# Splitting keys and queries of the last two row groups for all heads at once, with transfers inside SBUF

**Profile.** The page is one execution under the profiler, slowest core; times in us unless marked ns, Lnnn a source line. Parts: engine busy times, 40 slices in busy tenths (PEclk is TensorE's granted clock), DMA queues, the critical chain, the costliest instruction groups (busy, mean ns, idle before and its releaser), DMA issues.

```text
span 218.6 us, 4057 instructions; the slowest of 8 cores (214.7 to 218.6 us)
## 1 busy us (share of the span) xinstructions
PE 202.1 (92%) x1357; PEld 119.9 (55%) x1357; DVE 153.4 (70%) x441; ACT 111.9 (51%) x235; POOL 41.2 (19%) x41
## 2 busy tenths in 40 slices
PE   6599999948999999999999999999999999999970
PEld 2254344624546556576564785768467776676540
DVE  2638963835678871479888888898658877996734
ACT  8932022132881235983258845799365768442111
POOL 3014320010000000030000307560487830000000
PEclk9999999999999999999999999999599999999998
DMA  5899999999999993993000000000000000000000
GB/s 178 244 294 333 338 346 237 241 341 343 334 296 233 321 336 87 278 306 96 3 0 1 0 9 12 4 0 0 3 0 3 1 3 0 1 4 15 0 0 12
DMA packets 12292, 28.72 MB, mean 131 GB/s; under 512 B 1392, under 2 KB 3824, under 8 KB 12272
## 3 DMA queue, kind: packets, MB, share of 16 engines
q1 hardware_dynamic: 12272, 28.46, 42.5%
HBM read 28.19 MB, written 0.26 MB: 130 GB/s over the span
## 4 chain that ended last, share of the span: by engine, by line
PE 66%; SPq 13%; DMA 8%; DVE 6%; issue 3%; ACT 3%; DVEq 0%; ACTq 0%
PE bank_A L1318 18%; SPq L813 8%; DMA blocks<-adj_turned 8%; PE bank_O L1431 5%; PE bank_A L1397 3%; PE bank_S L1418 3%; PE bank_A L1418 3%; PE bank_S L1397 3%; SPq L805 3%; PE bank_O L1447 3%; PE bank_E L1418 2%; PE bank_E L1332 2%; DVE probs L782 2%; PE bank_S L1369 2%; PE bank_S L1364 1%
## 5 line engine op out<-in xcount | busy, mean ns | idle before, releaser
L1318 PE MATMUL bank_A<-blocks,xn 128*128 128x512 f32 x128 | 60.6, 597 | 2.5 <-DVE xn L899 2.2
L1318 PEld LDWEIGHTS bank_A<-blocks,xn 128*128 128x128 f32 x128 | 22.8, 190 | 23.7 <-issue 21.2
L782 POOL TENSOR_TENSOR probs<-probs 128x768 f32<-128x768 f32 (+3 forms) x12 | 18.5, 1551 | 86.1 <-PE bank_O L1431 85.5
L970 DVE TENSOR_REDUCE chunk_max<-bank_A 128x1 f32<-128x512 f32 (+1 forms) x31 | 19.9, 650 | 4.9 <-PE bank_A L1397 4.7
L970 DVE TENSOR_REDUCE chunk_max<-bank_S 128x1 f32<-128x512 f32 (+1 forms) x32 | 19.0, 602 | 5.3 <-PE bank_S L1397 5.0
L921 DVE CUSTOM_DVE_ANT_0 strips<-strips,blocks 128x512 f32<-128x512 f32 (+3 forms) x24 | 15.5, 652 | 6.0 <-DMA strips<-adj_rows 5.9
L1201 ACT ACTIVATE keys<-bank_S 32x512 fp32r<-32x512 f32 x32 | 18.8, 588 | 0.8 <-PE bank_S L1369 0.2
L921 DVE CUSTOM_DVE_ANT_0 probs<-probs,blocks 128x512 f32<-128x512 f32 (+3 forms) x16 | 10.0, 639 | 12.7 <-DMA probs<-adj_rows 12.7
L957 DVE TENSOR_TENSOR keys<-bank_S,keys 32x512 fp32r<-32x512 f32 x16 | 11.0, 686 | 8.6 <-ACT keys L1201 8.3
L782 POOL TENSOR_TENSOR blocks<-blocks 128x1024 f32<-128x1024 f32 x6 | 14.2, 2377 | 11.2 <-PE bank_O L1431 10.5
L1397 PE MATMUL bank_S<-keys,queries 96*128 96x512 f32 (+1 forms) x32 | 14.8, 462 | 0.0
(11 more groups left out here) (286 smaller groups left out, 395.7 us busy)
## 6 DMA issues: line engine op xcount, KB each, us to landing
blocks<-adj_turned SPq DMA_DIRECT2D x32, 512.0 KB, 13.9
strips<-adj_rows SPq DMA_DIRECT2D x15, 256.0 KB, 13.9
probs<-adj_rows SPq DMA_DIRECT2D x13, 256.0 KB, 15.3
x<-x_tokens SPq DMA_DIRECT2D x4, 256.0 KB, 8.5
pack<-weights SPq DMA_DIRECT2D x1, 837.5 KB, 17.2
strips<-adj_rows SPq DMA_DIRECT2D x3, 192.0 KB, 9.1
strips<-adj_rows SPq DMA_DIRECT2D x3, 128.0 KB, 8.7
pack<-weights SPq DMA_DIRECT2D x1, 320.0 KB, 10.2
```

What stands on the lines that cost most here:

```text
L782: last = engine.tensor_tensor(total, total, prob_view(other, strip, many), ALU.add)
L970: dve.reduce_max(chunk_max[:, g, 2 * h + half, c:c + 1], bank_of("chunk", i)[:, 0:cols], AX).then_inc(s["cmax"], 1)
L1318: last = pe.matmul(bank[:], xn[:, first + j, :], blocks[:, n % BLOCK_RING, j, :], start=i == 0 and j == 0, stop=i == BLOCKS - 1 and j == B ...
```

**Starting point.**

| | us |
|---|---|
| median of 3 runs | 224.5 (224.45 to 225.31) |
| profiled execution, its own time | 220.37 |
| its span, slowest core | 218.6 (cores 214.7 to 218.6) |
| PE busy | 202.1 (92%) |
| DVE busy | 153.4 (70%) |
| ACT busy | 111.9 (51%) |
| POOL busy | 41.2 (19%) |

**Computes.**

```python
x = x + gnn(layernorm(x), edge_features=adj, adj=adj)        # adj is 2048 x 2048
sx = einsum('bsh,ndh->bnsd', layernorm(x), hl_w) + hl_b      # nh = 4, d = 32
q = einsum('bnsd,neod->bneso', sx, wq)                       # ne = 4
k = einsum('bnsd,nod->bnso', sx, wk)
v = einsum('bnsd,nod->bnso', sx, wv)
scores = einsum('bnesd,bntd->bnest', q, k) * d ** 0.5 + causal
att = softmax(scores, axis=-1)
qkv = einsum('bnest,bntd->bnesd', att, v)
...  # gate over ne, layernorm, two 32 x 32 layers, layernorm, gate over heads
```

**Patch.** For row groups 2 and 3 the weights of keys and queries are reordered once by GpSimd (`by_row`), so that the projection's row is feature by head instead of head by feature. ScalarE then copies the high part of all 128 rows once, VectorE makes the low part once, both into slots of the strip ring that are free only after the last column sum of every group; and three transfers for keys and three for queries carry the parts inside SBUF to the three bands. Chunks wait for the transfers. Groups 0 and 1 are as before. RANKS and BUMPS, the constants by which the scheduler orders tasks, are all new, so every engine's order changes. Cut to its core:

```diff
+STACKED = (2, 3)
+STAGE_SLOTS = {2: 0, 3: 3}
...
-    "warm": (60.98, -105.65, 211.11, -129.23), "key_ones": (31.1, -91.37, 122.75, 317.48), "masks": (-88.61, 1, 1, 1),
...
-        add(("keys", g), "PE", (4 * GW, 0.05), [("sxT", g)], claim="ANY")
-        add(("queries", g), "PE", (2 * GW, 0.45), [("sxT", g)], claim="ANY")
-        for n in range(NH):
+        turned = [("by_row",)] if g in STACKED else []
+        add(("keys", g), "PE", (4 * GW, 0.05), [("sxT", g)] + turned, claim="ANY")
+        add(("queries", g), "PE", (2 * GW, 0.45), [("sxT", g)] + turned, claim="ANY")
+        if g in STACKED:
+            staged = [("col_sum", o, NG - 1) for o in range(NG)]
+            if g == STACKED[0]:
+                add(("by_row",), "POOL", 1.9, [("rest_w",)] + staged, shared=True)
+            add(("high_k", g), "ACT", 0.62, [("keys", g)] + staged)
+            add(("low_k", g), "DVE", 0.71, [("high_k", g)], free=("keys", g))
+            add(("high_q", g), "ACT", 0.41, [("queries", g)] + staged)
+            add(("low_q", g), "DVE", 0.44, [("high_q", g)], free=("queries", g))
+            for band in range(3):
+                add(("stack_k", g, band), "SP", 0.0, [("low_k" if band == 1 else "high_k", g)])
+                add(("stack_q", g, band), "SP", 0.0, [("low_q" if band == 2 else "high_q", g)])
+        for n in range(NH if g not in STACKED else 0):
...
+        def stage_k(g, low):
+
+            return strips[:, STAGE_SLOTS[g] + low, :]
+
+        def stage_q(g, low):
+
+            return strips[:, STAGE_SLOTS[g] + 2, EQ * low:EQ * low + EQ]
+
+        def by_row(x):
+
+            return strips[:, 6:8, :].rearrange("p t c -> p (t c)")[:, P * x:P * x + P]
...
+                elif kind == "stack_k":
+                    g, band = name[1:]
+                    low = band == 1
+                    before = "low_k" if low else "high_k"
+                    sp.wait_ge(s[before], nth(before, g))
+                    sp.dma_start(keys[D * band:D * band + D, :, group_cols(g)].bitcast(F32), stage_k(g, low)).then_inc(k_in[g], 16)
+                elif kind == "stack_q":
+                    g, band = name[1:]
+                    low = band == 2
+                    before = "low_q" if low else "high_q"
+                    sp.wait_ge(s[before], nth(before, g))
+                    sp.dma_start(queries[D * band:D * band + D, g].rearrange("r h i e q -> r h (i e q)").bitcast(F32), stage_q(g, low)
+                                 ).then_inc(q_in[g], 16)
...
+                elif kind == "by_row":
+                    for o in range(NG):
+                        pool.wait_ge(s["col_sum"], nth("col_sum", o, NG - 1))
+                    pool.wait_ge(rest_w_in, 16)
+                    for x in range(NE + 1):
+                        some = w["q"][:, P * x:P * x + P] if x < NE else w["k"]
+                        last = pool.tensor_copy(by_row(x).rearrange("p (d n) -> p d n", n=NH), some.rearrange("p (n d) -> p d n", d=D))
+                    last.then_inc(s["by_row"], 1)
...
-                    last = max(i for i, x in enumerate(CHUNKS) if x[0] == g and x[1] // 2 == hp)
-                    dve.wait_ge(s["cmax"], nth("cmax", last))
+                    dve.wait_ge(s["cmax"], max(nth("cmax", i) for i, x in enumerate(CHUNKS) if x[0] == g and x[1] // 2 == hp))
...
+                elif kind == "low_k":
+                    g = name[1]
+                    dve.wait_ge(s["high_k"], nth("high_k", g))
+                    dve.tensor_tensor(stage_k(g, 1).bitcast(F32R), bank_of("keys", g)[:], stage_k(g, 0), ALU.subtract).then_inc(s["low_k"], 1)
+                elif kind == "low_q":
+                    g = name[1]
+                    dve.wait_ge(s["high_q"], nth("high_q", g))
+                    dve.tensor_tensor(stage_q(g, 1).bitcast(F32R), bank_of("queries", g)[:, 0:EQ], stage_q(g, 0), ALU.subtract
+                                      ).then_inc(s["low_q"], 1)
...
+                elif kind in ("high_k", "high_q"):
+                    g = name[1]
+                    for o in range(NG):
+                        act.wait_ge(s["col_sum"], nth("col_sum", o, NG - 1))
+                    if kind == "high_k":
+                        act.wait_ge(s["keys"], nth("keys", g))
+                        act.activation(stage_k(g, 0).bitcast(F32R), bank_of("keys", g)[:], ACT.Copy).then_inc(s["high_k"], 1)
+                    else:
+                        act.wait_ge(s["queries"], nth("queries", g))
+                        act.activation(stage_q(g, 0).bitcast(F32R), bank_of("queries", g)[:, 0:EQ], ACT.Copy).then_inc(s["high_q"], 1)
...
+                    if g in STACKED:
+                        pe.wait_ge(s["by_row"], 1)
+                    pe.matmul(bank[:], by_row(NE) if g in STACKED else w["k"], sxT[:], start=True, stop=True).then_inc(s["keys"], 1)
...
+                        some = w["q"][:, P * e:P * e + P]
+                        last = pe.matmul(by_tile(bank[:, 0:EQ])[:, :, e, :], by_row(e) if g in STACKED else some,
...
+                    if g in STACKED:
+                        pe.wait_ge(q_in[g], 3 * 16)
+                    else:
+                        pe.wait_ge(s["lo_q"], nth("lo_q", g, h))
+                    if c in STACKED:
+                        pe.wait_ge(k_in[c], 3 * 16)
+                    else:
+                        pe.wait_ge(s["lo_k"], nth("lo_k", c, h))
```

More of the change, by code:

```diff
@@ L172, in first_query @@
     return NE * OT * (k - GT * g) if k >= GT * g else 0
+STACKED = (2, 3)
+STAGE_SLOTS = {2: 0, 3: 3}
 RANKS = {
-    "warm": (60.98, -105.65, 211.11, -129.23), "key_ones": (31.1, -91.37, 122.75, 317.48), "masks": (-88.61, 1, 1, 1),
-    "stats1": (7.27, -43.47, -709.42, 262.72), "rstd": (94.03, 234.59, -395.39, 93.94),
-    "refine": (424.13, -304.68, 43.38, -246.86), "xn": (-150.6, -155.22, -31.79, -77.27),
-    "xn_b": (91.11, 552.12, 343.94, 72.78), "bias": (-128.26, -168.86, 121.83, 1158.89),
@@ L181 @@
[L181 to L184, removed]
[4 rows of a table removed]
-    "features": (36.53, 7.55, 169.56, -1199.07), "sxT": (-105.43, -262.57, -168.56, 97.57),
-    "keys": (-88.09, 343.94, -48.37, -6.92), "queries": (-345.81, 588.42, -298.59, -158.58),
@@ L191 @@
[L191 to L206, removed]
[3 rows of a table removed]
-    "fxT": (139.98, -119.25, 6.59, 160.35), "nonzero": (169.28, -275.43, -284.99, -115.24),
[4 rows of a table removed]
-    "out_exp": (-167.35, 416.48, -71.46, -184.24), "result": (153.21, 15.62, -39.92, 210.52),
@@ L216 @@
[L216 to L221, removed]
@@ L222 @@
-    "centre_g": (135.99, 109.98, -165.03, 163.44), "gate_g": (-156.4, -43.57, 147.68, -97.91),
-    "gate_c": (-559.68, 218.53, -87.2, 223.08), "gate_cg": (-210.66, -202.64, 393.28, -60.62),
+    "by_row": (298.74, 1, 1, 1), "high_k": (1, 1, 512.13, 136.48), "low_k": (1, 1, 124.91, 66.41),
+    "high_q": (1, 1, -442.54, -714.68), "low_q": (1, 1, -211.94, 27.58), "stack_k": (1, 1, -210.01, -332.14),
+    "stack_q": (1, 1, 164.25, -154.44), "warm": (170.94, -9.01, 48.83, -237.24),
+    "key_ones": (-203.27, 221.78, 29.32, 103.29), "masks": (-253.12, 1, 1, 1),
@@ new lines @@
+    "stats1": (365.45, -218.97, 200.69, 170.96), "rstd": (-57.51, 37.76, 469.4, -22.05),
+    "refine": (-320.51, -28.21, 877.6, 564.33), "xn": (-138.21, 462.39, -287.47, -237.79),
+    "xn_b": (-100.95, -44.52, -168.4, 1090.08), "bias": (-0.64, 341.11, 115.35, -121.79),
+    "turn": (131.98, 391.97, -286.67, -161.86), "xnT": (2.05, -204.48, 122.62, 54.71),
+    "zero": (-205.61, -21.79, 183.65, 366.7), "cols": (57.39, 225.65, 387.93, 132.16),
+    "edge_sum": (482.11, 7.57, 96.2, 54.03), "nbr": (-454.23, -62.53, -27.59, -154.75),
@@ new lines @@
+    "base": (694.46, 203.87, 257.1, -549.64), "edge_w": (-75.26, 153.66, -117.7, 396.08),
[4 rows of a table added]
+    "features": (-20.3, -802, -278.06, -949.58), "sxT": (-152.25, 64.18, -296.35, 1094.32),
+    "keys": (-116.81, -117.68, -721.34, -186.67), "queries": (-176.6, -130.66, -7.65, -288.71),
+    "hi_k": (259.51, 93.56, -118.35, 565.58), "lo_k": (-27.6, 60.92, -933.69, 703.29),
+    "hi_q": (-0.02, -140.22, 370.08, -166.1), "lo_q": (-92.31, 209.62, -439.01, -17.97),
+    "values": (-362.51, -104.39, 4088.07, 180.38), "v": (-151.61, -105.78, 214.62, -867.13),
@@ new lines @@
+    "own": (272.97, 42.9, 65.47, -470.46), "own_back": (-84.69, -72.76, 128.55, -24.22),
+    "acc": (161.75, 113.48, 469.73, 667.79), "edge": (7.22, -248.8, 247.41, 166.69),
+    "col_sum": (182.49, -19.28, -146.32, -18.4), "chunk": (35.31, -616.46, -439.1, 143.5),
+    "cmax": (49.84, 1199.97, 165.38, 202.62), "row_max": (-194.99, -688.61, 531.98, 371),
+    "turn_max": (-232.03, 402.93, -88.64, -18.42), "max_rows": (116.07, -70.36, -414.2, -141.62),
+    "scores": (-1265.73, -699.14, -54.65, -559.36), "exp": (361.18, 255.06, 14.09, 237.5),
@@ new lines @@
+    "pv": (183.57, 40.88, 68.36, 168.19), "add_pair": (-78.78, -554.69, 20.92, -29.39),
```

(47 more changed lines are left out.)

**Effect.** The edit cost 7.7% of the run time.

The changed kernel takes 238.94 us (median of 4 runs, 238.19 to 239.97) against 224.47 us for the kernel before in the same session (222.65 to 225.31): a ratio of 1.0768, with a 95% interval of 1.0722 to 1.0814. The profiled execution's span is 237.2 us on the slowest core (core 0), 231.8 on the fastest.

The account below looks back on a forecast made before the run. From about 48 us TensorE was taken to bound the kernel. Most of 3.4 us of clock loss plus about 1.5 us of waits, less some 2.4 us for group 2's gate, gave 2.5 us saved: 222.0 us, range 218.0 to 226.5.

Parts of the forecast that it names:

- the price of the transfers: Twelve transfers inside SBUF, groups 2 and 3: cost is latency only, a few us by estimate, at DMA share about 0.01.
- other scores were to cover the transfers: At the twelve transfers inside SBUF: other scores can cover their latency of a few us.
- The clock had the wrong sign: After 150 us, granted clock 0.66 for 10 us: the change wins back most of the 3.4 us lost.
- The gain: On the path: 2.5 us saved, where TensorE runs short of work because ScalarE or VectorE is late.
- The arithmetic of the savings: Splits of groups 2 and 3: net 13.5 us less work on ScalarE and 6.6 us less on VectorE.
- High shares of ScalarE and VectorE in 140 to 150 us: Row group 3's split: VectorE busy 9.59 and ScalarE 9.51 of 10 us, claimed as where TensorE runs short of work.
- The 1.5 us of TensorE waits: Around 145 us: TensorE waits for the maxima and splits, about 1.5 us, counted as saved.
- The wait for the last column sums: Gate at group 2, where everything now waits for those sums: some 2.4 us lost; the plan must pull them forward.
- The slower outcome that the forecast named: Group 2's split waits for sums, GpSimd weight copies and transfers; chunks 3 us later, new clock dip, about 227 us; slower 0.24.

**Why the prediction was wrong.**

**The cause.** The changed kernel takes 238.94 us, 1.0768 of the time before, because its transfers inside SBUF land on 32 partitions. The six of one row group (three of 256 KB, three of 128 KB), run alone, take 10.8 us to 32 partitions and 5.2 us to 128. With the same bytes landing on 128 partitions the whole kernel takes 0.9985 of the time before (221.11 us); with them on 32 and all else equal, 1.0768 (238.80 us). The difference, 0.078 of the 222.9 us that the kernel before took beside them, is 17.5 us. It has two parts: TensorE idles for 4.58 and 3.94 us in the changed kernel's trace, together 8.5 us, and the granted clock falls within each wait and stays at the lower level behind it; with dummy matmuls filling both waits the kernel takes 230.49 us, 1.0397, which gives the clock about 8 us. The rest, about 1 us, is within the intervals of the ratios.

**The step that failed: the price of the transfers.** The prediction took them for latency only, "a few us by estimate", because the DMA share was about 0.01 where they were put. An idle queue says nothing of a transfer's rate. A 32 KB transfer alone takes 1.87 us; the bytes of six transfers add almost 9 us, at 1152 KB in 10.81 - 1.87 us = 132 GB/s. The Trainium skill states the mechanism (SBUF — State Buffer, "Door 1: The DMA port swizzle"): DMA bandwidth goes by how many of the 16 SBUF ports the partitions reach, and partitions 0 to 31 reach 8. The doubling from 5.21 to 10.81 us agrees in direction. The Trainium skill's 189 GB/s for one transfer of 1 MiB to 32 partitions, fixed time included, is well above what was measured here the same way, 1152 KB in 10.81 us or 109 GB/s, and the measurement decides. How the time splits among the three bands was not measured.

**The step beside it: other scores were to cover the transfers.** TensorE works through a fixed order. The scheduler planned it with each of these transfers landing 2.3 us behind its issue (its constant LANDING) and no cost for the bytes. Its next instruction was a chunk of the group in flight, and nothing behind that could pass it. So every us by which the landing was underestimated, beyond the work already placed ahead of the wait, became idle time: 4.58 us of it at group 2 and 3.94 us at group 3. With the same order and the transfers on 128 partitions the longest such wait on the slowest core is 0.3 us.

**The clock had the wrong sign.** The prediction counted 3.4 us back from the lower clock between 150 and 160 us of the kernel before. In the change, TensorE falls idle first and the clock drops within the idle time: 0.64 and 0.67 around the first hole (125 to 135 us), then 0.56, 0.50, 0.50 and 0.74 from 160 to 180 us. The Trainium skill says the same (TensorE: Matmul & The Clock Gate, "HAM oscillation — how this bites in real kernels"): a wait for DMA can drop the clock so that the next work starts cold. The trace agrees, and with both waits filled by dummy matmuls core 4's clock is 1.00 from 160 to 165 us and 0.89 from 165 to 180, where the change has 0.50 and 0.76.

**The gain was not there to be had.** The arithmetic of the savings was right: full-height copies of 597 and 384 ns replace eight of 588 ns and eight of 0.38 us per group, and the busy time falls from 111.9 to 97.9 us on ScalarE and from 153.4 to 146.8 us on VectorE; 13.5 and 6.6 us less were forecast. But with the transfers made cheap, by an eighth of their bytes or by a wide destination, the kernel is at 0.9959 and 0.9985 of before, not at the 0.989 that was forecast. TensorE explains it: from 110 to 150 us core 4's trace shows it busy 39.91 of 40 us in the kernel before and 39.83 with wide transfers. High shares of ScalarE and VectorE in 140 to 150 us were not a limit that TensorE stood behind. The 1.5 us of TensorE waits that the forecast counted around 145 us stand in no row: TensorE is busy 9.91 of those 10 us, and the trace of the kernel before, core 2, lists no wait of it from 130 to 160 us. The clock dip of the kernel before from 150 to 160 us was priced about right, but it was not there on every core: the granted clock was 0.66 on core 2, 0.83 on core 0 and 1.00 on core 4, and core 4 was 3.4 us shorter than core 2 (215.2 against 218.6 us). That the dip goes does not shorten the slowest core. With wide transfers the slowest is core 6, 219.3 us; it has a clock of 1.00 from 150 to 160 us, but between 100 and 110 us its TensorE is busy 8.05 of 10 us at a clock of 0.83, before any split of group 2.

**The wait for the last column sums**, priced at 2.4 us, did not come as a wait. The new order pulled the sums forward, as the forecast said that it must: the last of them begins at 110.41 instead of 123.09 us on core 0, and at 105.69 instead of 122.14 us on core 2. GpSimd's copies of the weights, which wait for them, are done by 113.0 us on core 0, and `sxT` (group 2's normalised features, the input of its projections) begins only at 114.41:

```profile
110.41 0.49 PE L1401 MATMUL bank_E<-strips,ones 128*32 128x384 f32 x1
111.19 1.79 POOL L901 COPY strips<-pack 128x128 f32<-128x128 f32 x5 [17.48 <-PE bank_E L1401]
114.41 0.69 ACT L1253 ACTIVATE sxT<-bank_S,pack 128x512 f32<-128x512 f32 x1 [1.67 <-PE bank_S L1433]
```

What shows instead is that `sxT` itself comes later in the new order, at 114.41 instead of 108.50 us on core 0 and at 109.68 instead of 107.55 on core 2. In the kernels with cheap transfers this order is in place and the total is that of before, so its cost and the savings may cancel; neither was measured by itself.

**The slower outcome that the forecast named** had its parts (late chunks, a new clock dip), with the transfers as one of three causes, but was sized at chunks 3 us late and 227 us. On core 0 the first chunk of group 2 came at 128.86 instead of 119.13 us, 9.7 us later; on core 2 at 124.13 instead of 118.18, 6.0 us later.

**What to carry to other kernels.**

Price a transfer by its destination's partitions as well as its bytes: a gather onto 32 partitions cost twice the time of the same bytes across 128 here. Before moving work from compute engines to DMA, measure that very transfer alone, all of its group issued back to back, and put that number into the plan, because an engine with a fixed order turns each us of error into idle time. A TensorE wait of 4 us in a busy stretch cost about double here (8.5 us idle, about 8 us more by the clock), so look at the granted clock behind each wait. And a busy ScalarE or VectorE is worth relieving only where TensorE is seen to stand idle behind it.

**What was not expected of the hardware.**

- The rate of transfers inside SBUF onto 32 partitions, 132 GB/s for six back to back, while the profile shows all DMA engines busy (share 1.09 at 136 GB/s): the share says that they are occupied, not that they are fast.
- The destination counts from memory as well: 256 KB in 3.66 us to 32 partitions, 2.70 us to 128.
- How much a filled wait is worth: 37 dummy matmuls that compute nothing made the changed kernel about 8 us faster.
